# GpSimd takes three of every eight products by C in the scan stage of a Mamba block

**Trace summary.** How to read it: one execution, slowest core, us unless ns; L and a number is a source line. 1 busy time by engine, 2 the same in 40 slices (tenths; PEclk the granted TensorE clock), 3 DMA queues, 4 the chain that set the end, 5 groups by cost and what they waited for, 6 DMA issues and landing times. The chain is left out here.

```text
span 2266.1 us, 28343 instructions
## 1 busy us (share of the span) xinstructions
PE 1881.4 (83%) x8910; PEld 1438.1 (63%) x8910; DVE 1700.7 (75%) x2166; ACT 1211.8 (53%) x2613; POOL 1104.4 (49%) x567
## 2 busy tenths in 40 slices
PE   5889999899999745789898998989898864587777
PEld 4778888788878634676666766667766652244333
DVE  5564545645554523999999999999999995888885
ACT  2333333333334315676776758585766654666665
POOL 3221112212120044787787868788777971344442
PEclk9999999999999967999999999999999997789998
DMA  7000001000000102020110102020101304000000
GB/s 255 19 20 19 19 19 37 19 19 19 24 31 0 74 0 77 0 78 1 41 37 22 57 3 75 1 79 1 66 13 40 112 1 176 0 14 14 14 14 19
DMA packets 27422, 86.58 MB, mean 38 GB/s; under 512 B 4408, under 2 KB 5696, under 8 KB 23616
## 3 DMA queue, kind: packets, MB, share of 16 engines
q1 hardware_dynamic: 27328, 85.45, 10.6%
HBM read 80.98 MB, written 4.46 MB: 38 GB/s over the span
## 5 line engine op out<-in xcount | busy, mean ns | idle before, releaser
L1179 PE MATMUL psY<-hs,ident 128*128 128x256 f32 x2048 | 520.4, 403 | 122.4 <-DVE hs L968 63.4
L858 POOL TENSOR_TENSOR hs<-duT,bc 128x1024 f32<-128x1024 f32 x256 | 596.2, 2358 | 1.6 <-POOL duT L866 1.5
L1179 PEld LDWEIGHTS psY<-hs,ident 128*128 128x128 f32 x2048 | 401.1, 200 | 225.0 <-DVE hs L968 83.1
L960 DVE TENSOR_TENSOR_SCAN psA<-psA,hs 128x1024 f32<-128x1024 f32 x192 | 439.5, 2289 | 27.6 <-ACT psA L1056 24.7
L1056 ACT ACTIVATE psA<-dtT,decay 128x252 f32<-128x252 f32 x1024 | 423.7, 460 | 0.2
L347 DVE TENSOR_REDUCE nmax<-psS 128x2 f32<-128x512 f32 x128 | 88.4, 691 | 276.0 <-PE psS L582 275.5
L1201 PE MATMUL psP<-xnT,winT 128*128 128x256 f32 x1024 | 254.0, 405 | 27.2 <-DVE uT L947 17.4
L460 ACT ACTIVATE prob<-psS,nmax 128x256 f32<-128x256 f32 x256 | 107.5, 472 | 311.2 <-DVE nmax L347 311.2
L1201 PEld LDWEIGHTS psP<-xnT,winT 128*128 128x128 f32 x1024 | 208.7, 206 | 68.2 <-DVE uT L947 18.6
L874 POOL TENSOR_TENSOR hs<-hs,bc 128x1024 f32<-128x1024 f32 x64 | 157.5, 2461 | 188.5 <-DVE hs L960 188.4
L968 DVE TENSOR_TENSOR hs<-psA,bc 128x1024 f32<-128x1024 f32 x192 | 233.8, 1218 | 4.7
(11 more groups left out here) (221 smaller groups left out, 3274.2 us busy)
## 6 DMA issues: line engine op xcount, KB each, us to landing
bc<-ssm_rows SPq DMA_DIRECT2D x64, 512.0 KB, 3.7
ctx_raw<-in_ctxT SPq DMA_DIRECT2D x16, 1024.0 KB, 4.8
w_raw<-in_w SPq DMA_DIRECT2D x2, 4096.0 KB, 18.4
xres<-in_x SPq DMA_DIRECT2D x4, 1024.0 KB, 14.7
winT<-in_win SPq DMA_DIRECT2D x1, 4096.0 KB, 12.3
winT<-in_w SPq DMA_DIRECT2D x1, 4096.0 KB, 15.3
out_x<-out_row SPq DMA_DIRECT2D x16, 256.0 KB, 2.0
wkv_raw<-in_wkvT SPq DMA_DIRECT2D x2, 1024.0 KB, 10.2
```

What stands on the lines that cost most here:

```text
L858: pool.tensor_tensor(hs[:, s % RING], duT[:, s // 4, :].unsqueeze(1).to_broadcast([P, NQ, TG]), bc[:, 0, q * NQ:(q + 1) * NQ, :], ALU.mult ...
L960: dve.tensor_tensor_scan(b if s % 4 == POOLQ else a, a, b, 0.0, ALU.mult, ALU.add).then_inc(scan_made, 1)
L1179: ins = pe.matmul(psY[:, k % 2, 0:TG], c["ident"][:], hs[:, s % RING, n, :], start=False, stop=(s % 4 == 3 and n == NQ - 1))
```

**Timings so far.**

| what | before |
|---|---|
| median of three runs | 2272.76 us |
| the profiled execution: its time, its span | 2267.85 us, 2266.1 us |
| scan stage: first to last dt\*u\*B on GpSimd starts | 881.3 to 1861.1 us |
| busy over the whole span | PE 83%, VectorE 75%, ScalarE 53%, GpSimd 49% |
| products by C | VectorE 192 of 1218 ns, GpSimd 64 of 2461 ns |
| scans | 256 of 2.28 to 2.29 us |

**Task.**

```python
dt = jax.nn.softplus(x_ssm[..., -1:] * dt_w[:, 0] + dt_b)
B_p = x_ssm[..., :STATE]
C_p = x_ssm[..., STATE:2 * STATE]
A = -jnp.exp(A_log)
def step(h, inp):
    dt_t, B_t, C_t, u_t = inp
    dA = jnp.exp(dt_t[..., None] * A)
    h = dA * h + (dt_t * u_t)[..., None] * B_t[:, None, :]
    y_t = jnp.sum(h * C_t[:, None, :], axis=-1) + D_param * u_t
    return (h, y_t)
...
y = y * _silu(z)
return jnp.einsum('ble,de->bld', y, out_proj_w) + residual
```

**Change tried.** GpSimd's products are those of slots 1, 4 and 6 of each eight (12 of 32 in a group) in place of slots 1 and 5 (8 of 32). The waits are counted over lists of slots instead of by a formula.

```diff
-POOLQ = 1
+POOLED = [s for s in range(SLOTS) if s % 8 in (1, 4, 6)]
+KEPT = [s for s in range(SLOTS) if s not in POOLED]
...
+def count(slots, g, s):
+    return len(slots) * g + sum(1 for r in slots if r <= s)
+def last_of(slots, q):
+    return max((s for s in slots if s % 4 == q), default=None)
+def first_of(slots, q):
+    return min((s for s in slots if s % 4 == q), default=None)
...
 # SyncE: the rows of C are loaded again once their last readers are done
-                        elif not first and q == POOLQ:
-                            wait(hc2_made, EC * g)
                         elif not first:
-                            wait(hc_made, 3 * EC * g - 3 + ORDER[q])
+                            if last_of(POOLED, q) is not None:
+                                wait(hc2_made, count(POOLED, g - 1, last_of(POOLED, q)))
+                            wait(hc_made, count(KEPT, g - 1, last_of(KEPT, q)))
...
 # GpSimd
-                    if s >= BEHIND and (s - BEHIND) % 4 == POOLQ:
+                    if s - BEHIND in POOLED:
                         read_out(g, s - BEHIND)
...
 # VectorE
-                dve.tensor_tensor_scan(b if s % 4 == POOLQ else a, a, b, 0.0, ALU.mult, ALU.add).then_inc(scan_made, 1)
+                dve.tensor_tensor_scan(b if s in POOLED else a, a, b, 0.0, ALU.mult, ALU.add).then_inc(scan_made, 1)
...
-                    if s % 4 != POOLQ:
+                    if s in KEPT:
                         read_out(g, s)
...
 # ScalarE: decays of slot s wait for what freed psA in slot s - 2
+                    f, r = (g, s - 2) if s > 1 else (g - 1, s - 2 + SLOTS)
+                    if r in POOLED:
+                        act.wait_ge(scan_made, SLOTS * f + r + 1)
                     else:
-                        act.wait_ge(hc_made, products(g, s - 2))
+                        act.wait_ge(hc_made, count(KEPT, f, r))
...
 # TensorE
-                if s % 4 == POOLQ:
-                    pe.wait_ge(hc2_made, EC * g + k + 1)
+                if s in POOLED:
+                    pe.wait_ge(hc2_made, count(POOLED, g, s))
```

More of the change, by code:

```diff
@@ L730, in load_mamba @@
     sp.dma_start(w["vec"][:], io["vec"]).then_inc(w["in"], 16)
-ORDER = [n + 1 - (n >= POOLQ) for n in range(NQ)]
-def products(g, s):
-    return 3 * EC * g + 3 * (s // 4) + ORDER[s % 4]
+def count(slots, g, s):
[4 more added lines that the diff above has]
+    return min((s for s in slots if s % 4 == q), default=None)
 def mamba(nc, io, c, xres, statsin, statsout, w, w1_in):
@@ L868, in read_out @@
             def read_out(g, s):
-                if s == POOLQ:
-                    pool.wait_ge(bC_in[POOLQ], 16 * g + 16)
+                q = s % 4
+                if s == first_of(POOLED, q):
+                    pool.wait_ge(bC_in[q], 16 * g + 16)
                 pool.wait_ge(scan_made, SLOTS * g + s + 1)
                 h = hs[:, s % RING]
-                pool.tensor_tensor(h, h, bc[:, 1, POOLQ * NQ:(POOLQ + 1) * NQ, :], ALU.mult).then_inc(hc2_made, 1)
+                pool.tensor_tensor(h, h, bc[:, 1, q * NQ:(q + 1) * NQ, :], ALU.mult).then_inc(hc2_made, 1)
             def group(g, p, before=True, after=True):
@@ L880, in group @@
                     drive(g, s)
-                    if s >= BEHIND and (s - BEHIND) % 4 == POOLQ:
+                    if s - BEHIND in POOLED:
                         read_out(g, s - BEHIND)
-                    elif before and (s - BEHIND) % 4 == POOLQ:
+                    elif before and s - BEHIND + SLOTS in POOLED:
                         read_out(g - 1, s - BEHIND + SLOTS)
@@ L893, in _ @@
             group(NG - 1, 1, after=False)
-            read_out(NG - 1, SLOTS - 4 + POOLQ)
+            for s in POOLED:
+                if s >= SLOTS - BEHIND:
+                    read_out(NG - 1, s)
         @block.vector
@@ L959, in scan @@
                 a, b = psA[:, s % 2].rearrange("p n b t -> p (n b t)"), hs[:, s % RING].rearrange("p n t -> p (n t)")
-                dve.tensor_tensor_scan(b if s % 4 == POOLQ else a, a, b, 0.0, ALU.mult, ALU.add).then_inc(scan_made, 1)
+                dve.tensor_tensor_scan(b if s in POOLED else a, a, b, 0.0, ALU.mult, ALU.add).then_inc(scan_made, 1)
             def read_out(g, s):
                 q = s % 4
-                if s < 4:
+                if s == first_of(KEPT, q):
                     dve.wait_ge(bC_in[q], 16 * g + 16)
@@ L1173, in add_states @@
                     pe.matmul(psY[:, k % 2, 0:TG], diag[:, k, :], uT[p][:, k, :], start=True, stop=False)
-                if s % 4 == POOLQ:
-                    pe.wait_ge(hc2_made, EC * g + k + 1)
+                if s in POOLED:
+                    pe.wait_ge(hc2_made, count(POOLED, g, s))
                 else:
-                    pe.wait_ge(hc_made, products(g, s))
+                    pe.wait_ge(hc_made, count(KEPT, g, s))
                 for n in range(NQ):
```

**Predicted.** The prediction took VectorE to bound the kernel in seven groups, saving 34 us; less 3 us in the last group and 4 us for waits, that made 27 us, so 2245 us, between 2232 and 2264.

**Effect.** Change in run time: +0.98%.

The change made the kernel slower: 2293.64 us (median of 6 runs, 2286.5 to 2296.2) against 2272.89 us for the kernel before in the same session (6 runs). The ratio is 1.0098, with a 95% interval of 1.0075 to 1.0121.

The account below looks back on a forecast made before the run.

Parts of the forecast that it names:

- Durations: In the scan stage, one product was taken as 1217 ns on VectorE and 2447 ns on GpSimd.
- That GpSimd keeps up at about 3.4 us a slot: In the scan stage, GpSimd's work per slot rises from 3.12 to 3.42 us, staying under VectorE's 3.77 us.
- That VectorE stays the bound in seven groups, worth 34 us: In all groups but the last, VectorE's slot falls by 0.15 us to 3.77 us and sets the pace, saving 34 us.
- The 4 us taken off for waits for decays and for TensorE: In the scan stage, scans waiting for decays and TensorE's smaller slack behind GpSimd's products cost 4 us.
- That the last group loses 3 us to GpSimd: In the last group, GpSimd at 3.4 us a slot sets the pace over VectorE's 3.15, losing about 3 us.
- The rival that was priced at 2289 us: GpSimd's in-order queue keeps 1.5 us of each 3.2 us wait, its slot is 3.99 us; slower had chance 0.06.

**Why the prediction was wrong.**

The forecast was 2245 us and faster; the kernel takes 2293.6 us against 2272.9 and is slower. Of the 49 us between forecast and measurement, 38 went when TensorE's order was changed as told next.

**The main cause.** TensorE's queue is in order, and the change puts GpSimd's product of slot 22 right ahead of the projection of slot 23, which ScalarE and VectorE need for the next group. So the projection waits for GpSimd too, ScalarE waits for the projection with the decays behind it in its queue, and VectorE waits for the decays. With that one projection issued ahead of the sums of slot 22, and nothing else changed, the kernel took 2263.3 us, 30 us less. With all five such projections moved ahead it took 2255.8 us, faster than before by 0.6% (0.9918 to 0.9964), with all twelve products still on GpSimd. In the kernel before, moving one product of GpSimd from slot 21 to slot 22, at the same amount of work, cost 15.7 us (2288.6 us), though GpSimd began that product 0.08 us after its scan.

**Durations: right.** VectorE's product took 1219 ns and GpSimd's 2420 ns where 1217 and 2447 had been read from the kernel before.

**That GpSimd keeps up at about 3.4 us a slot: right as a mean, and not enough.** In 600 us of the kernel after, GpSimd waited 76.6 us for scans, and its dt\*u\*B delayed VectorE by 2.9 us. But a product ends 2.34 us after GpSimd starts it, where VectorE's took 1.2 us, and what counts is who stands behind it. The prediction gave two slots 7.5 us, and GpSimd 7.2 us of work in them. That was wrong where it mattered: slots are not equally long, since VectorE's work for the next group falls into some of them. From the scan of slot 20 to that of slot 22 it was 6.1 us, and GpSimd needed 7.0, so this product began 0.9 us late. Above all, the prediction asked whether GpSimd has room for the product and not what TensorE's queue holds after it.

**That VectorE stays the bound in seven groups, worth 34 us: the step that failed.** VectorE was busy for some 145 of every 150 us before and 137 after. It runs in a loop with the work for the next group: projection on TensorE, copy or tanh on ScalarE, convolution or gate on VectorE, and the decays in ScalarE's queue behind them. Its idle time rose from 3.7 to 12.5 us in a group, which is more than the four products give, and the group went from 125.6 to 130.3 us. Even with all five projections moved ahead a group takes 125.0 us against 125.6, so most of the 4.9 us saved in it is lost. VectorE's waits take 2.4 us of it (6.1 against 3.7 us, with new ones in slots 5, 13 and 21). Another 1.3 us goes to its two softplus additions, which took 3.7 us a group against 2.4, as GpSimd was at work beside the second one. With half of the output projection left out as well, slot 13's wait fell from 1.9 to 0.4 us and the group to 122.8 us, so part of that rest is TensorE's own burst of work in slots 4 to 10. The kernel took 2241.1 us then, but about 7 us of its 14.7 us lie behind the last scan.

**The 4 us taken off for waits for decays and for TensorE: right in kind, far too small.** VectorE's waits grew by 8.8 us in each of the repeated groups, some 60 us over seven. They are not mostly scans following each other too closely, as was said: it is above all the late tanh that holds the decays. A part of the size is TensorE's clock, for which the prediction had no term. After the 3.2 us of idle time at slot 22 the granted clock was 0.54 and eight matmuls took 3.49 us, where eight took 1.99 us at full clock after such a wait. In the six repeated groups the sums of this slot took 3.5 to 3.6 us in five; in the sixth they took 2.5 us, and the projection behind them 4.8 us in place of 3.6. In the kernel before with the one product moved to slot 22 the clock fell in one of the six repeated groups: VectorE lost 4.6 us behind the projection there and 3.0 us in the five at full clock, after waits of TensorE of 1.7 to 2.6 us. By that difference of 1.6 us, and seven groups with a fallen clock, about 11 of the 30 us are the clock's. This is an estimate, as no run held the clock.

**That the last group loses 3 us to GpSimd: wrong.** It got shorter by 2.8 us (102.9 to 100.1 us from first to last scan, 3.2 us a slot, where the prediction had GpSimd at 3.4). There is no projection for a next group in it, and part of the saving shows.

**The rival that was priced at 2289 us: near the number, wrong in mechanism.** It had GpSimd's slot at 3.99 us with half of its waits kept. GpSimd's work was the same in the kernel that took 2255.8 us. Its lateness is a small part only: the product began 0.9 us after the scan at slot 22, 0.6 to 1.3 us at slots 25, 28 and 30, and 0.1 to 0.2 us at the other eight. With the one projection moved ahead and the product of slot 22 as late, 30 us were gone.

**What to carry to other kernels.**

When an operation moves to a slower engine, look in the queue of the engine that consumes it for what is issued right behind the consumer, and follow that to the engine that sets the pace. An engine that is 97% busy can still be held by a loop through the others; a saving on it is worth only what the loop has in slack. If independent work stands behind a wait on a slow producer, issue it ahead of the wait: here one such exchange was worth 30 us.

**What the runs showed of the hardware that was not expected.**

- An idle time of 2.6 to 3.2 us of TensorE was often followed by sums at half the granted clock. Eight matmuls took up to 3.8 us in those cases and 1.99 us in others after the same idle time (slot 14 of the kernel after: 2.62 us idle, then 1.99 us in three of the repeated groups and 3.4 to 3.8 in three). So a wait on a slow producer can cost about 1.6 us more than its length, and in the kernel before with one product moved to slot 22 VectorE's loss behind it grew by as much (3.0 to 4.6 us).
- VectorE's softplus addition, with both inputs in SBUF, took 1.20 us alone and up to 3.11 us where GpSimd was at work when it began, and GpSimd's product beside it 3.35 us in place of 2.36. Where VectorE's addition began first, as for the second half in the kernels before and after, it kept its 1.20 us, and the product that GpSimd began 0.16 us later took 3.24 us. These times look as if the one that starts second waits for the other. VectorE's products by C, which read psA in PSUM, kept their 1.22 us beside GpSimd. The rows are of the kernel with all five projections ahead:

```profile
1390.75 4.70 POOL L867 TENSOR_TENSOR hs<-duT,bc 128x1024 f32<-128x1024 f32 x2
...
1393.42 3.11 DVE L965 TENSOR_TENSOR dtT<-dtT,log1p 128x1024 f32<-128x1024 f32 x1
...
1395.38 3.35 POOL L884 TENSOR_TENSOR hs<-hs,bc 128x1024 f32<-128x1024 f32 x1
```

The Trainium skill (GPSIMD Engine Reference, section 1. Specifications) says that GpSimd shares its SBUF interfaces with VectorE and that they contend where a VectorE instruction has two SBUF inputs; these rows agree.
